# The first attention's turned outputs in the ring of score banks, and the expert layers' second half of tokens in two pieces

## The chip, the cores and the metric

One Trainium2 chip, all of its 8 cores. Each core runs the same program on its own data and writes its own output; the cores exchange nothing. Two cores share one of the four sequences: both compute its first attention, its first expert layer and its second attention in full, and each writes one half of the tokens of the last expert layer. The metric is the device time of the slowest core, in microseconds (us).

## The reference

The input is x, 4 sequences of 1024 tokens with 128 features (float32). Four residual steps follow each other, each on a layer-normalized x:

```python
x = x + attn_a(layernorm(x))   # 16 heads of 8, bias log(exp(-|pos_i - pos_j|) + 1e-8), projection with bias
x = x + ffn(layernorm(x))
x = x + attn_b(layernorm(x))   # 16 heads of 64, normalized q and k, 2 null keys, ALiBi, causal
x = x + ffn(layernorm(x))      # same weights as above

def ffn(x):                    # x: tokens of one sequence
    g = (relu(x @ gate_w1.T + gate_b1) @ gate_w2.T + gate_b2).mean(over tokens)   # 8 numbers
    mW1, mW2 = W1 + sum_e g[e] * TW1[e], W2 + sum_e g[e] * TW2[e]
    mb1, mb2 = b1 + g @ Tb1, b2 + g @ Tb2
    return gelu(x @ mW1.T + mb1) @ mW2.T + mb2
```

The gate is a mean over all 1024 tokens of a sequence. So no mixed weight is known before the gate's activations of every token are summed.

## The kernel before, in words

The sequence lies as 8 tiles of 128 tokens (NT = 8). Every engine has its own program in each section (a Block); semaphores order them, and a section begins when all engines have ended the one before it.

**First attention** (`attend_a`, L788 on). The 16 heads are taken as 8 pairs (NPAIR) of 16 steps (STEPS), g = 0 to 127. In step g TensorE's program (L1180 on) holds two score matmuls (L1085) into a ring of three PSUM banks `psS`, two matmuls of maxima for step g + 14 (LEAD, L1093) into one of two buffers `psM`, and the values of step g - 4 (LAG, L1155) into `psO`. ScalarE takes each score bank as an exp (L992), in the order of the list `scored`, VectorE reduces each `psM` buffer to its maxima (L1006), in the order of the list `uses`. GpSimd multiplies some of the exps by `near` (L940), and splits the maxima of 8 steps into three bfloat16 parts (`split_max`, L925 to L931, in steps 1 and 9); TensorE turns these (`turn_max`, L1123, steps 4 and 12) in a bank of the `psS` ring, ScalarE copies them (L981), and SyncE sends them into `q` for the scores.

When the values of a pair are complete, ScalarE copies `psO` to `oT` (step 3 of the next pair, L973), GpSimd weighs it by `aa_back` (step 4, L945), and in step 7 (OUT) TensorE turns it (`turn_out`, L1130: four float32 matmuls of 36 columns, eight records) into a `psM` buffer, which takes a place in the order of the maxima. VectorE then takes the reciprocal of the row sums (L1024) and multiplies (L1028, twice) from that buffer (`normalize`). In step 9 (SPLIT) GpSimd splits the result in two float16 parts (`split_steps`, L875 and L876). Pair 7's output is turned behind the loop.

**Expert layer** (`ffn`, L322 on, twice: `project` true behind the first attention, false at the end). Tokens go in two halves, j = 0 and 1, of four tiles. VectorE computes moments (L413, L416) and variance (L421), ScalarE the root (L558), VectorE the reciprocal (L438) and the normalized tiles (L425). TensorE turns the tiles (L641) into `psT`, ScalarE copies them to `xnT` (L562), TensorE multiplies with the gate's weights (L646) into `psG`, and ScalarE takes the activation with its sum over the tokens (L568), `hsum[:, j]`. `expert_gates` (L661) multiplies these sums into a column, VectorE makes `mixer` of it (L451), and TensorE's `mix` (L684) adds the eight experts' weights, weighed, to the base weights. These base weights are put in PSUM by `base` (L655), `unread(n)` (L651) issues n float32 matmuls of 256 columns whose result nobody reads. In TensorE's order these two stand between the steps of the gate. `up` (L696) and `down` (L703) are the two layers of the expert; `down` writes `psD[j]`, `add_down` (L485) adds it to x. In the first layer (`project`), `add_down`, moments, variance and `normalize_twice` follow for each half: x is normalized for keys and values (`xn`, L425) and once more for queries (`xq`, L504 on VectorE, L605 on ScalarE), both are turned (L641) and copied to `xlT` (L608) and `xqT` (L612).

In the last layer GpSimd begins with `xmine`, the selection of the core's half of x (L539, L540, L542), and VectorE selects the same half of `xnT` (L472, L473).

**Between them** `out_b` (L2005 on) ends the second attention: its output tiles are turned, copied and multiplied with Wout into two banks (L1983), and `add` (L2000) adds each bank of four tiles to x. VectorE also takes moments, variance and the normalization of the first half there (L2043 to L2055), ahead of the second addition.

## Time and profile before

| | |
|---|---|
| median of 3 runs | 577.72 us (577.71 to 579.13) |
| the profiled execution | 577.5 us |
| its span, slowest core | 575.7 us (cores: 572.2 to 575.7) |
| TensorE matmuls busy | 535.0 us, 93% |
| VectorE | 435.3 us, 76% |
| ScalarE | 416.6 us, 72% |
| GpSimd | 280.6 us, 49% |
| mean granted TensorE clock | 0.982 of full |

The sections begin at about 0 (projection of the first attention), 28 (first attention, its steps from 45 to 206), 210 (first expert layer), 256 (second attention), 552 (second expert layer). The profile is of one execution, on the slowest core. A line of the timeline merges like instructions that follow each other, so its duration is that of the group (x8: eight of them). Instructions overlap by about 0.1 us, and the ends of matmuls are modelled. The bracket at its end gives the idle time before it and what released it. PE is TensorE, PEld its weight loads, DVE VectorE, ACT ScalarE, POOL GpSimd; a q behind a name is the engine's sequencer.

### The profile page before, as it was taken

To read this page: it belongs to the slowest core of one execution; us is meant where nothing else is said; L and a number is where in the kernel's file an instruction comes from. 1 tells how busy PE (TensorE), PEld (TensorE's weight loads), DVE (VectorE), ACT (ScalarE), POOL (GpSimd) and SP (SyncE) were. 2 spreads that over 40 slices of the span, in tenths; PEclk is the share of its full clock that TensorE was granted. 3 is DMA by queue.
4 is the path that set the end of the run, shared out by engine and by line. 5 is a ranking of instruction groups with operands and counts; after the bars stand their busy time and mean duration, and the time that the engine had idled before them with its cause. 6 is when DMAs were issued, how large, how long until landed. Compare 5 with 4: busy or idle time off the path is not lost. (4 is left out here: it accounts for less than half of the span.)

```text
span 575.7 us, 16583 instructions; the slowest of 8 cores (572.2 to 575.7 us)
## 1 busy us (share of the span) xinstructions
PE 535.0 (93%) x6603; PEld 339.5 (59%) x6603; DVE 435.3 (76%) x781; ACT 416.6 (72%) x827; POOL 280.6 (49%) x387
## 2 busy tenths in 40 slices
PE   3999999999999998999889999998989899999987
PEld 2433333333333345674456898895459688989864
DVE  4599999999999115159986998966986799896361
ACT  2607998898899833448855889896995488989742
POOL 5124645755664530107834566663880356656130
PEclk9999999999999999999987999998999799999999
DMA  4422112211201029004540000002144000000440
GB/s 114 153 53 65 36 17 50 68 42 44 66 3 45 3 75 330 35 1 96 129 114 18 3 3 4 4 3 65 30 122 110 2 4 4 3 4 3 146 149 19
DMA packets 30301, 32.17 MB, mean 56 GB/s; under 512 B 7309, under 2 KB 24983, under 8 KB 29599
## 3 DMA queue, kind: packets, MB, share of 16 engines
q1 hardware_dynamic: 30057, 30.91, 19.6%
q8 instruction: 54, 0.88, 0.7%
q10 hardware_dynamic: 168, 0.20, 0.2%
q14 instruction: 22, 0.18, 0.1%
HBM read 21.73 MB, written 1.84 MB: 41 GB/s over the span
## 5 line engine op out<-in xcount | busy, mean ns | idle before, releaser
L992 ACT ACTIVATE aa_prob<-aa_psS 128x512 f32<-128x512 f32 x256 | 138.8, 597 | 20.7 <-PE aa_psS L1085 17.8
L1006 DVE TENSOR_REDUCE aa_mx<-aa_psM 128x2 f32<-128x1024 f32 x128 | 148.4, 1217 | 4.7 <-PE aa_psM L1093 4.5
L1871 ACT ACTIVATE tb_hi<-b_psS 128x512 f16<-128x512 f32 x144 | 88.1, 612 | 31.2 <-PE b_psS L1765 25.8
L1923 POOL TENSOR_TENSOR tb_lo<-tb_full,tb_hi 128x512 f16<-128x512 f32 x64 | 73.9, 1157 | 71.2 <-ACT tb_full L1871 70.5
L1398 DVE TENSOR_REDUCE tb_nm<-b_psM 128x1 f32<-128x512 f32 (+7 forms) x128 | 92.0, 751 | 11.6 <-PE b_psM L1375 10.3
L1764 PE MATMUL b_psS<-tb_qa,tb_ka 128*128 128x128 f16 x576 | 89.6, 222 | 2.4 <-DMA tb_qb<-tb_turned 0.6
L1765 PE MATMUL b_psS<-tb_qb,tb_kb 94*128 94x128 f16 x576 | 89.3, 222 | 0.0
L1871 ACT ACTIVATE tb_full<-b_psS 128x512 f32<-128x512 f32 x144 | 88.3, 613 | 0.0
L1085 PE MATMUL aa_psS<-aa_q,aa_k 51*128 51x512 bf16 x256 | 80.6, 382 | 4.5 <-ACT aa_prob L992 3.6
L1093 PE MATMUL aa_psM<-aa_k,aa_q 48*128 48x512 bf16 x256 | 72.8, 382 | 0.0
L1944 DVE TENSOR_TENSOR tb_lo<-tb_full,tb_hi 128x512 f16<-128x512 f32 x80 | 56.0, 700 | 17.6 <-ACT tb_full L1871 17.1
L1799 PE MATMUL b_psO<-tb_v,tb_hi 128*128 128x65 f16 x576 | 66.5, 194 | 0.9 <-POOL tb_lo L1923 0.9
L1801 PE MATMUL b_psO<-tb_v,tb_lo 128*128 128x65 f16 x576 | 66.7, 194 | 0.0
L1800 PE MATMUL b_psO<-tb_v,tb_hi 128*128 128x64 f16 x576 | 66.4, 192 | 0.0
L940 POOL TENSOR_TENSOR aa_prob<-aa_prob,aa_near 128x256 f32<-128x256 f32 x64 | 46.5, 732 | 37.3 <-ACT aa_prob L992 37.3
L1764 PEld LDWEIGHTS b_psS<-tb_qa,tb_ka 128*128 128x128 f16 x576 | 55.7, 99 | 5.6 <-ACT tb_full L1871 3.5
L1765 PEld LDWEIGHTS b_psS<-tb_qb,tb_kb 94*128 94x128 f16 x576 | 57.1, 99 | 0.3 <-issue 0.3
L1799 PEld LDWEIGHTS b_psO<-tb_v,tb_hi 128*128 128x128 f16 x576 | 54.2, 98 | 4.5 <-ACT tb_full L1871 1.0
L1373 PE MATMUL b_psM<-tb_kc,tb_qb 91*128 91x512 f16 x192 | 51.7, 342 | 2.6 <-DVE tb_nm L1398 1.4
L1800 PEld LDWEIGHTS b_psO<-tb_v,tb_hi 128*128 128x128 f16 x576 | 53.0, 98 | 0.8 <-issue 0.3
L1801 PEld LDWEIGHTS b_psO<-tb_v,tb_lo 128*128 128x128 f16 x576 | 53.0, 97 | 0.0
L1085 PEld LDWEIGHTS aa_psS<-aa_q,aa_k 51*128 51x128 bf16 x256 | 17.1, 94 | 44.6 <-ACT aa_prob L992 37.4
(266 smaller groups left out, 1095.6 us busy)
## 6 DMA issues: line engine op xcount, KB each, us to landing
tw<-in_tw_dram SPq DMA_DIRECT2D x2, 2048.0 KB, 13.3
perm<-in_perm_dram SPq DMA_DIRECT2D x8, 256.0 KB, 2.9
tb_kb<-tb_ka SPq DMA_DIRECT2D x8, 256.0 KB, 3.8
tb_ka<-tb_ka SPq DMA_DIRECT2D x8, 256.0 KB, 3.7
tb_qa<-in_tw_dram SPq DMA_DIRECT2D x1, 2048.0 KB, 10.4
tb_ka<-in_tw_dram SPq DMA_DIRECT2D x1, 2048.0 KB, 15.7
parts<-pa_parts SPq DMA_DIRECT2D x3, 512.0 KB, 2.9
tb_qb<-tb_qa SPq DMA_DIRECT2D x6, 256.0 KB, 3.2
```

Of the source, the lines that this page charges most:

```text
L992: nc.scalar.activation(prob[:, g % RING, h, :], psS[n % 3][:], ACT.Exp).then_inc(exp_done, 1)
L1006: v.tensor_reduce(mx[:, part, :, tile], buffer_of(("max", u))[:].rearrange("p (h q) -> p h q", h=2), AX.X, ALU.max, negate=True).then_inc( ...
L1085: mm.matmul(psS[n % 3][:], head(k, rows[h], i * 2 + h, kb * P, (kb + 1) * P), head(q, rows[h], i * 2 + h, half * 512, half * 512 + 512), s ...
L1093: return mm.matmul(buffer_of(("max", u))[:, h * 512:h * 512 + 512], head(q, qk_rows[h], p * 2 + h, qb * P, (qb + 1) * P), head(k, qk_rows[ ...
L1398: ins = v.tensor_reduce(nm[:, q:q + 1], M[:, col:col + (q + 1) * P], AX.X, ALU.max, negate=True)
L1764: m.matmul(out, row("ka", P, n, *keys), row("qa", P, n, *queries), start=True, stop=False)
L1765: ins = m.matmul(out, row("kb", B_ROWS, n, *keys), row("qb", B_ROWS, n, *queries), start=False, stop=(q != kb))
L1799: m.matmul(out, hi[:, r, cols], v1, start=False, stop=False, skip_group_check=True)
L1800: m.matmul(out[:, 0:DB], hi[:, r, cols], v2, start=False, stop=False, skip_group_check=True)
L1801: ins = m.matmul(out, lo[:, r, cols], v1, start=False, stop=(q == kb), skip_group_check=True)
L1871: a.activation(to[:, r, :], psS[(par + u) % 2][:], ACT.Exp).then_inc(s["exp_done"], 1)
L1923: p.tensor_tensor(lo[:, r, :], full[:, r, :], hi[:, r, :], ALU.subtract).then_inc(s["lo_pool"], 1)
```

## The change

**First attention.** For pairs 0 to 5 the output is turned into a bank of the `psS` ring instead of a `psM` buffer: its place is in `scored`, behind the scores of step 7, not in `uses`. ScalarE copies its 144 columns to a new tile `turned`. VectorE takes the reciprocal from there in step 8 (INVERT), behind that step's maximum. GpSimd does the two multiplications in step 9, ahead of the split. Pair 6 goes through `psM` as before, and pair 7 behind the loop. `take_out` has no wait for the turn of the pair before it any more.

**Expert layers.** The second half of the tokens is two pieces of two tiles (PIECES). Normalization, turn, copy, gate matmul, activation and its sum go by pieces; the third gate matmul writes the first columns of `psG` again, behind the activation of the first half. The factor 1/L of the mean goes from `hwide` to the row gates. TensorE's `base(1, 0)` and `base(1, 1)` now both stand behind the gates, and the `unread` between turn and gate is gone. `down` of the second half writes two banks, and in the first layer each piece is added and gets its moments by itself. At that layer's end TensorE's `unread` behind the second half's turns go from 2 + 4 to 2. In the last layer GpSimd's selections wait for all three activations.

**`out_b`.** The second half of the product goes to two banks, its additions are by pieces, and the moments of tiles 4 and 5 are taken between them; the last layer takes those of tiles 6 and 7 only.

```diff
+PIECES = ((0, NT // 2), (NT // 2, 3 * NT // 4), (3 * NT // 4, NT))
...
+        def wide(x, p):
+
+            return x[:, PIECES[p][0] * P:PIECES[p][1] * P]
...
+        def turned_at(p):
+
+            return (psT[:, 0:W], psT[:, W:W + W // 2], psT[:, W // 2:W])[p]
...
+        def gated_at(p):
+
+            return (psG[:, 0:W], psG[:, W:W + W // 2], psG[:, 0:W // 2])[p]
...
+                    for p in range(j, 2 * j + 1):
+                        scale(p, xn, rstd, s["xn_ready"])
...
+                    dve.wait_ge(s["relu"], len(PIECES))
+                    v.scalar_tensor_tensor(out=hwide[:], in0=hsum[:, 0:1].broadcast_to([P, P]), scalar=hsum[:, 1:2],
+                                           in1=hsum[:, 2:3].broadcast_to([P, P]), op0=ALU.add, op1=ALU.add)\
+                     .then_inc(s["hwide"], 1)
...
+                def add_down_piece(p):
+                    a, z = PIECES[p]
+                    dve.wait_ge(s["mb2_added"], 2)
+                    dve.wait_ge(s["down"], p + 1)
+                    x = t["x"][:, 0, a:z, :]
+                    v.tensor_tensor(x, x, psD[p % 2][:, 0:W // 2].rearrange("p (t e) -> p t e", e=D), ALU.add)\
+                     .then_inc(s["x_done"], 1)
+                    dve.wait_ge(s["x_done"], p + 1)
+                    moments(a, z)
...
+                        scale(2, xn, rstd, s["xl_ready"])
+                        dve.wait_ge(s["xl_ready"], 3)
...
+                add_down(0)
+                if project:
+                    dve.wait_ge(s["x_done"], 1)
+                    moments(*PIECES[0])
+                    variance(0, s["var_b"])
+                    normalize_twice(0)
+                    add_down_piece(1)
+                    add_down_piece(2)
+                    variance(1, s["var_b"])
+                    normalize_twice(1)
...
+                    pool.wait_ge(s["relu"], len(PIECES))
...
+                copy_xn(2)
                 gate(1)
+                gate(2)
...
+                    for p in range(3):
+                        pe.wait_ge(s["relu"], p + 1)
+                        ins = m.matmul(psU[1][:, 0:1], gw2rep, hsum[:, p:p + 1], start=(p == 0), stop=(p == 2))
...
                 def down(j, i):
-                    at, k = (j, i) if project else divmod(i, H // 2)
+                    at, k = (0, i) if project and j == 0 else divmod(i, H // 2)
+                    if project and j:
+
+                        at = 1 - at
+                        if at == 0:
+                            pe.wait_ge(s["x_done"], 1)
                     out = psD[at][:, k * P:(k + 1) * P]
                     for f in range(FB):
                         ins = m.matmul(out, u[:, j, f, i * P:(i + 1) * P], mw2[:, f * P:(f + 1) * P],
                                        start=(f == 0), stop=(f == FB - 1))
-                    if i == H - 1 or not project and i == H // 2 - 1:
+                    if i == H - 1 or (j or not project) and i == H // 2 - 1:
                         ins.then_inc(s["down"], 1)
...
-                for j in range(2):
-                    if project:
-                        pe.wait_ge(s["x_in"], j + 1)
-                    turn(xn, s["xn_ready"], j, psT, s["xn_turned"])
-                    if j == 0:
-                        base(0, 0)
-                        base(0, 1)
-                    else:
-                        unread(1)
-                    gate(j)
-                    base(1, j)
-                    if j == 0 and project:
-                        unread(2)
+                turn_piece(xn, s["xn_ready"], 0, s["xn_turned"])
+                base(0, 0)
+                base(0, 1)
+                gate(0)
+                if project:
+                    unread(2)
+                    pe.wait_ge(s["x_in"], 2)
+                turn_piece(xn, s["xn_ready"], 1, s["xn_turned"])
+                turn_piece(xn, s["xn_ready"], 2, s["xn_turned"])
+                gate(1)
+                gate(2)
+                base(1, 0)
+                base(1, 1)
...
-                    for j in range(2):
-                        turn(xn, s["xl_ready"], j, psT, s["xl_turned"])
-
-                        unread(2)
-                        turn(xq, s["xq_ready"], j, psG, s["xq_turned"], 1 + 2 * j)
-                        unread(4)
+                    turn_piece(xn, s["xl_ready"], 0, s["xl_turned"])
+                    unread(2)
+                    turn(xq, s["xq_ready"], 0, H, psG[:, 0:W], s["xq_turned"], 1)
+                    unread(4)
+                    turn_piece(xn, s["xl_ready"], 1, s["xl_turned"])
+                    turn_piece(xn, s["xl_ready"], 2, s["xl_turned"])
+                    turn(xq, s["xq_ready"], H, NT, psG[:, W:L], s["xq_turned"], 3)
+                    unread(2)
...
+    INVERT = 8
...
-        if at == OUT and i > 0:
+        if at == OUT and i == NPAIR - 1:
             out.append(("out", i - 1))
         return out
+
+    def out_behind(g):
+
+        i, at = divmod(g, STEPS)
+        return i - 1 if at == OUT and 0 < i < NPAIR - 1 else None
...
+        if out_behind(g) is not None:
+            scored.append(("out", out_behind(g)))
...
+        def weighed(o, i, h):
+
+            to = t["o_a"][:, :, i * 2 + h, :].rearrange("p (c f) e -> p f c e", f=2)
+            return (to, o[:, :, 2 * h:2 * h + 2, 0:DA].rearrange("p c f e -> p f c e"),
+                    rsum[:, :, 2 * h:2 * h + 2].rearrange("p c f -> p f c").unsqueeze(3)
+                    .broadcast_to([P, 2, NT // 2, DA]), ALU.mult)
...
                 if at == SPLIT and 0 < i < NPAIR - 1:
-                    pool.wait_ge(use_done, number["out", i - 1] + 1)
+                    pool.wait_ge(inverted, whole_of(i - 1) + 1)
+                    for h in range(2):
+                        g_.tensor_tensor(*weighed(by_column(turned), i - 1, h)).then_inc(inverted, 1)
+                    pool.wait_ge(inverted, whole_of(i))
...
+                if out_behind(g) is not None:
+                    n = taken["out", out_behind(g)]
+                    act.wait_ge(s_ready, n + 1)
+                    if out_behind(g) > 0:
+                        act.wait_ge(inverted, whole_of(out_behind(g)))
+                    nc.scalar.activation(turned[:], psS[n % 3][:, 0:NT // 2 * 4 * VG], ACT.Copy).then_inc(exp_done, 1)
...
+                if at == INVERT and 0 < i < NPAIR - 1:
+                    dve.wait_ge(exp_done, taken["out", i - 1] + 1)
+                    if i > 1:
+                        dve.wait_ge(inverted, whole_of(i - 1))
+                    v.reciprocal(rsum[:], by_column(turned)[:, :, :, DA]).then_inc(inverted, 1)
...
+                ringed = ("out", i) in taken
+                if ringed:
+                    n = taken["out", i]
+                    pe.wait_ge(exp_done, n - 2)
+                    to = psS[n % 3]
+                else:
+                    pe.wait_ge(use_done, number["out", i] - 1)
+                    to = buffer_of(("out", i))
...
+                if out_behind(g) is not None:
+                    turn_out(out_behind(g))
...
+        out.add_piece(dve, 1).then_inc(f["norm_step"], 1)
+        dve.wait_ge(f["norm_step"], 4)
+        for i in range(*PIECES[1]):
+            ins = v.bn_stats(stats[:, i, :], t["x"][:, 0, i, :])
+        ins.then_inc(f["norm_step"], 1)
+        dve.wait_ge(f["norm_step"], 5)
+        for i in range(*PIECES[1]):
+            v.bn_aggr(mv[:, i, :], stats[:, i, :])
+        out.add_piece(dve, 2).then_inc(s["out_added"], 1)
...
-            banks = [t["psM0"][:, i * 512:(i + 1) * 512] for i in range(2)]
+            banks = [t["psM0"][:, i * 512:(i + 1) * 512] for i in range(2)] + [t["psM1"][:, 0:512]]
```

## Rows read from the trace of the kernel before

**Rows 1.** Stretches, one pair: us, busy us of each engine, clock, DMA share, GB/s.

```profile
89.10:109.10 20.00, 19.41 (x235) 7.25 (x234) 19.23 (x22) 17.87 (x36) 12.06 (x21) 1.00 0.19 41
```

**Rows 2.** Timeline around step 7 of a pair: start, us, engine, line, instruction, count.

```profile
93.84 1.08 PE L1130 MATMUL aa_psM<-aa_pick,aa_oT 128*128 128x36 f32 x8
...
94.96 0.26 DVE L1024 RECIPROCAL aa_rsum<-aa_psM 128x16 f32<-128x16 f32 x1 [0.31 <-PE aa_psM L1130]
...
95.28 5.52 ACT L992 ACTIVATE aa_prob<-aa_psS 128x512 f32<-128x512 f32 x10 [1.04 <-PE aa_psS L1085]
...
95.64 2.36 DVE L1006 TENSOR_REDUCE aa_mx<-aa_psM 128x2 f32<-128x1024 f32 x2
```

**Rows 3.** Timeline, maxima in the middle of a pair, and scores of the last pair.

```profile
98.12 9.13 DVE L1006 TENSOR_REDUCE aa_mx<-aa_psM 128x2 f32<-128x1024 f32 x8
...
99.39 0.10 PEld L1093 LDWEIGHTS aa_psM<-aa_k,aa_q 48*128 48x128 bf16 x2
...
196.30 0.39 PE L1085 MATMUL aa_psS<-aa_q,aa_k 51*128 51x512 bf16 x1
...
197.41 0.39 PE L1085 MATMUL aa_psS<-aa_q,aa_k 51*128 51x512 bf16 x1
```

**Rows 4.** Timeline, GpSimd around steps 4 to 9, and TensorE's turn of maxima.

```profile
89.81 1.28 POOL L945 TENSOR_TENSOR aa_oT<-aa_oT,aa_back 128x512 f32<-128x512 f32 x1
...
96.05 0.43 POOL L876 TENSOR_TENSOR opart<-o,opart 128x128 f16<-128x128 f32 x1
...
98.36 0.19 POOL L925 CAST aa_mparts<-aa_most 128x8 bf16<-128x8 f32 x1 [1.89 <-DVE aa_most L1017]
...
99.16 0.20 POOL L931 TENSOR_TENSOR aa_mparts<-aa_mrest,aa_mparts 128x8 bf16<-128x8 f32 x1
...
100.50 0.23 PE L1123 MATMUL aa_psS<-identb,aa_mparts 128*128 128x128 bf16 x1
```

**Rows 5.** Groups by form (us busy, mean ns), and timeline of the first layer's gate.

```profile
L592 ACT ACTIVATE f_mw<-f_psD 128x256 f32<-128x256 f32 x4 | 1.5, 384 | 2.1 <-PE f_psD L684 2.1
...
222.83 1.11 DVE L425 TENSOR_SCALAR f_xn<-x,norm_mv,norm_rstd 128x128 f32<-128x128 f32 x4
...
226.56 0.69 ACT L568 ACTIVATE f_hrelu<-f_psG,gb 128x512 f32<-128x512 f32 x1 [1.22 <-PE f_psG L646]
...
227.23 0.55 PE L661 MATMUL f_psU<-f_hsum,gmix 128*128 128x1 f32 x4
...
227.90 0.29 DVE L451 SCALAR_TENSOR_TENSOR f_mixer<-gmix,f_psU,f_maskb 128x64 f32<-128x64 f32 x1 [0.16 <-PE f_psU L661]
```

**Rows 6.** Timeline of the first expert layer's end and the next section's start.

```profile
248.13 0.65 DVE L485 TENSOR_TENSOR x<-x,f_psD 128x512 f32<-128x512 f32 x1
...
250.14 0.17 DVE L421 TENSOR_SCALAR norm_var<-norm_mv 128x4 f32<-128x4 f32 x1
...
254.22 1.89 PE L651 MATMUL f_psU<-w,identf 128*128 128x256 f32 x8
...
254.42 0.78 ACT L612 ACTIVATE xqT<-f_psG,wb_norm_b,wb_norm_g 128x512 f32<-128x512 f32 x1 [0.69 <-PE f_psG L641]
...
256.41 0.67 PE L1435 MATMUL b_psM<-wb_big,xqT 128*128 128x512 f32 x1 [0.30 <-PEq L401]
```

**Rows 7.** Timeline around the second expert layer's gate, and durations of line 425.

```profile
551.06 0.69 DVE L2000 TENSOR_TENSOR x<-x,b_psM 128x512 f32<-128x512 f32 x1 [0.63 <-PE b_psM L1983]
...
558.98 0.55 PE L661 MATMUL f_psU<-f_hsum,gmix 128*128 128x1 f32 x4
...
L425 DVE TENSOR_SCALAR f_xn<-x,norm_mv,norm_rstd x16: 338/340/347, 218.4 to 252.0; 128x128 f32<-128x128 f32 x16
...
L425 DVE TENSOR_SCALAR xlT<-x,norm_mv,norm_rstd x4: 333/604/761, 554.0 to 555.2; 128x128 f32<-128x128 f32 x4
```

**Rows 8.** Stretches in the second attention, columns as in rows 1.

```profile
290.00:292.00 2.00, 1.16 (x16) 0.70 (x13) 1.32 (x3) 1.74 (x3) 1.95 (x3) 0.99 0.55 133
...
292.00:294.00 2.00, 2.00 (x11) 1.01 (x9) 1.83 (x4) 0.75 (x1) 0.13 (x1) 0.50 0.83 202
```

More of the change, by code:

```diff
@@ L636, in project_out, with turn, turn_piece, gate @@
                     ins.then_inc(s["projected"], 1)
[L638 to L641 removed]
+                def turn(of, ready, a, z, to, turned, count):
+                    pe.wait_ge(ready, count)
+                    for i in range(a, z):
+                        ins = m.transpose(to[:, (i - a) * P:(i - a + 1) * P], of[:, i, :], t["identf"][:])
                     ins.then_inc(turned, 1)
[L644 to L646 removed]
+                def turn_piece(of, ready, p, turned):
+                    turn(of, ready, *PIECES[p], turned_at(p), turned, p + 1)
+                def gate(p):
+                    pe.wait_ge(s["xnT_copied"], p + 1)
+                    if p == 2:
+                        pe.wait_ge(s["relu"], 1)
+                    m.matmul(gated_at(p), t["gw1"][:], wide(xnT, p), start=True, stop=True).then_inc(s["gated"], 1)
                 def unread(n):
```

105 lines of the change are left out of this document (50 added, 55 removed).

## The prediction

> **What bounds the kernel now.** I read the table of cores first, then the page's busy shares, then the stretches that the diff touches: one pair of heads in the first attention, and in each expert layer the way from the normalized tokens to the mixed weights, and its end. The profiled execution took 577.5 us (span 575.7, so 1.8 around it), 0.2 below the median of 577.72.
>
> In one pair of the first attention (20.0 us) TensorE is busy 19.4 and VectorE 19.2 [rows 1], so the busy shares don't decide; the rows inside the pair do. Late in the stage, when VectorE has no maxima left, the score matmuls of two steps still start 1.11 us apart (196.30 and 197.41) [rows 3], the same distance as in steps with maxima. So TensorE's own program (scores, maxima, values) sets the step. VectorE needs 9.13 us for eight maxima, 1.13 from start to start: it is not the bound but falls behind, and once per pair a maximum's weights wait for it (99.39 where the scores of that step started at 99.29) [rows 3]. At the step of "out" TensorE spends 1.0 us on the turn (93.84 to 94.92), in which ScalarE runs dry for 1.04 [rows 2].
>
> The expert layers are serial: each engine's piece waits for the one before. There the chain of waits is read, not the shares.
>
> **First attention: the turned outputs.** The turn keeps its eight matmul records in its old place in TensorE's order, so its 1.0 us stays. What moves, for pairs 0 to 5:
> - VectorE loses the two multiplications; reciprocal and multiplications lie between 94.96 and 95.64, 0.68 us [rows 2]. Its next maximum has its scores at about 95.5 (TensorE works from 94.85, 0.6 us), so it can start 0.15 earlier, not 0.68. It then has to take the reciprocal, 0.26 us [rows 2], in the stretch in which it never pauses; a short instruction there moves the next by its length less 0.08, so by 0.17. Net +0.02: nothing.
> - ScalarE gains a copy of 144 columns, between its 0.38 for 256 columns [rows 5] and nothing: about 0.3. It becomes possible at 94.96 and ends at 95.25; ScalarE's next score comes at 95.28, its 1.04 us of idling being the cover [rows 2]. Without it the copy would cost 0.3 a pair, 1.8 in all.
> - Behind that copy are queued the exps of step 8, and TensorE's first score of step 9 (95.97 before) reuses its bank. It is free at 95.3, 0.7 ahead.
> - GpSimd gains two multiplications of 128x64 behind its waits. Nearest rows: 0.43 for 128x128 and 1.28 for 128x512 [rows 4]; I take 0.3 each, nearest the first. Queued behind them are the split of the output and the split of the maxima, for which TensorE's turn waits at 100.50. Now the latter runs from 98.36 to 99.36 [rows 4], over 1.1 ahead. With the reciprocal done at about 96.9, 0.6 of multiplications and 0.8 of output split give 98.4, which is no later than now.
>
> Sum of this part: 0. Bounds: if the reciprocal fits in at no cost, VectorE is 0.15 ahead and TensorE's late maxima go, 6 x 0.15 = 0.9 gained; if it costs its full 0.26 and is paid at the late maximum, 6 x 0.1 = 0.6 lost.
>
> **First expert layer, gate.** The second half now comes as two pieces of two tiles. Before, turn, copy, gate matmul and activation (from 226.56, its sum read out by 227.34) stood in series behind the four normalizations, 222.83 to 223.94 [rows 5]. With pieces, two tiles are there at 223.43, half a us earlier; a copy of 256 columns takes 0.38 [rows 5], an activation with its sum about 0.6 (0.69 for 512 columns, less 0.2, plus the reading), and the steps overlap: first copy 224.04 to 224.42 (0.15 to start a turn, 0.45 for it), second 224.52 to 224.90, gate matmuls from 224.47 and 224.95 (0.69 each to their end), activations to 225.8 and 226.4. ScalarE is thus 0.9 earlier, but TensorE has its own order: two base matmuls (of 256 columns, two records each) and one filler now stand behind both gates: TensorE can issue again at 225.48, and 6 records of 0.215 end at 226.77. The expert sum starts there instead of 227.23 [rows 5], and has three terms instead of two, 0.13 x 2 more. Mixer: 227.90 - 0.46 + 0.26, so **0.2 gained**.
>
> **First expert layer, end.** VectorE's chain for the second half gets longer: before, addition at 248.13, statistics, and the variance at 250.14 [rows 6]. After: two additions of 0.42, two rounds of statistics (0.47 and 0.25) and their waits, 2.5 us, variance at 250.63, **0.5 later**. It pays nothing by itself, since the pieces' products are there by 248 anyway. But the last wait is another: the section ended with TensorE's four fillers, 254.22 to 256.11, and the second attention began at 256.41 with a TensorE wait as releaser; ScalarE's last copy ended at 255.20 [rows 6]. After, with the distances as before behind the variance: normalized pieces at 252.35 and 252.95, scaled ones at 253.5, turned from 253.53 to 254.13 without the fillers that stood between, last copy to 254.94, two fillers to 255.0. Both engines end at 255.0: **1.1 gained**. Here stalls go (fillers), and the ScalarE copy is next, 0.1 behind.
>
> **Second expert layer.** The block before it now also takes the statistics of tiles 4 and 5. VectorE's last addition was 551.06 to 551.75 [rows 7]; it idled 0.6 before. First piece added from 550.4 (0.42), statistics 0.75, second piece from 551.5 to 551.9: the layer starts 0.2 later. VectorE's remaining statistics are two tiles, 0.5 shorter. ScalarE comes with its root 0.15 earlier. Then the big term: the four normalizations took 604 ns each here (median) and 340 in the first layer, where GpSimd was still [rows 7]; here it ran its selections of x. They are now held until all three activations, so I take 0.26 from start to start: pieces at 554.5 and 555.0 instead of 555.76. ScalarE's activation of the first half ends at 555.5 and is what is late next: copies to 556.1, gates from 555.91 and 556.43, activations to 557.8. TensorE: 556.86 + 6 x 0.215 = 558.15 for the expert sum instead of 558.98 [rows 7], less 0.26 for its third term: **0.5 gained**. The selections (4.4 us) now end near 562.3, and are wanted at 567.2: covered.
> GpSimd now works beside VectorE's mixer step. The rows show 1.8 times for a normalization beside GpSimd [rows 7]; on the mixer's 0.29 us [rows 5] that would be 0.2 and leave 0.3 of the 0.5. I take none, since only the normalization is shown slowed. The Trainium skill (GPSIMD Engine Reference, Key points) speaks against the move here: GpSimd shares its SBUF interfaces with VectorE, and contends also with instructions that have two SBUF inputs, which the mixer step has; by it the gain would be the 0.3. No row of before has such an instruction beside GpSimd in this layer.
>
> **Sum.** 0 + 0.2 + 1.1 + 0.5 = 1.8, less 0.1 for the reciprocals: 577.5 - 1.7 = 575.8 against the profiled execution, 576.0 against the median.
>
> **Rivals.**
> (A) The ring frees VectorE more than I reckon: the reciprocal hides, 0.9 more. For: VectorE never pauses over ten maxima, and TensorE waits for it [rows 3]. Against: the start after the turn is TensorE's. 575.1.
> (B) The gate pieces gain nothing and the mixer is slowed; only the tail is left, 0.9 to 1.1: 576.8. For: TensorE's order, not ScalarE, is last at the expert sum, so any more filler time eats it. Against: 0.46 of that order is plainly shorter.
> (C) TensorE's clock falls at the start of the second attention. Four fillers go, and what stands last is turns behind idling. For: at 292 to 294 the granted clock was 0.50 (1.2 GHz) after a stretch in which TensorE was busy 1.16 of 2 us [rows 8]; the projections after 256.41 run densely, so each us of them at half clock costs one. It decides if the clock falls before TensorE has taken up that work. 0 to 5.6 us of work are affected; at 3, 575.8 + 3 = 579. Against: at 256.41 TensorE had been idle only 0.30 us, and the fillers that stay keep it so within 0.1. The Trainium skill (TensorE: Matmul & The Clock Gate, Part 4) says that transposes don't count as busy for the clock in the way matmuls do; by it the turns at the end are no cover, and this case would come true.
> (D) The change doesn't do what it says: GpSimd's multiplications, on strided heads, cost over 0.8 us each instead of 0.3, the split of the maxima ends after 100.5, and TensorE waits in each of six pairs. At 1.28 each [rows 4] the wait would be about 1 us, 6 in all: 581. Against: 0.43 for twice the elements.
>
> **How the numbers follow.** Forecast 0.42, A 0.26, B 0.17, C 0.08, D 0.04, rest 0.03. A measurement of this kernel can tell about 0.3%, 1.73 us, from no change: below 575.99 is faster. My forecast lies on that edge, so half of it counts as faster (0.21), all of A, and a bit of the rest: 0.50. Same: half of the forecast, B and part of the rest, 0.40. Slower: C, unless short, D, and what the clock does elsewhere: 0.10. The range takes in A with 0.5 for the unknown costs, and on the other side no gain at all: 574.6 to 577.9.
>
> **What would show each step.** In the pair: maxima still 1.13 apart, the turn still followed by 1.0 us of ScalarE gap, now with a short copy in it, and ten steps still 1.11 apart; the window of a pair still 20.0 to 20.1. Split of the maxima before the turn by over half a us. First layer: the expert sum begins 0.4 to 0.5 earlier and the mixer 0.2 (both against the layer's start); after the addition that ends the first half, the variance comes 0.5 later and the next section's first matmul 1.1 earlier. Second layer: normalizations at 340 ns, expert sum 0.8 earlier less 0.2 of start. I am wrong if a pair's length changes by over 0.1, if the section's end is held by something other than TensorE's fillers, or if the granted clock at the second attention's start isn't full.

## The result, and the profile after

The changed kernel takes 576.71 us (median of 22 runs, 575.82 to 586.52); the kernel before, timed beside it, 578.64 (22 runs, 577.0 to 588.21). The ratio is 0.997, with a 95% interval of 0.996 to 0.998. The predicted 576.0 was 0.7 too low, inside its range. But that the sum came out near is luck: its first term, the first attention, was set at nothing and is a loss of 1.6 us, and against it stand a larger gain in the second expert layer than reckoned and less time at half clock, which was in no term. Ratios, and the table of cores at the end, leave out executions in which the cores of one die took over 1% longer at a lower granted clock; medians hold all.

The table of cores is read first again.

```profile
core 0: 570.6 us, clock 0.985
core 1: 571.9 us, clock 0.985
...
core 7: 574.7 us, clock 0.972
```

Cores 4 to 7 ran parts of this execution at a granted clock of 0.81, cores 0 to 3 not; so the stages are compared on core 1, which was also the slowest core of before's profile (575.7 us, level with core 3). It was so in the timed executions too: in 21 of the changed kernel's 22, cores 0 to 3 have a mean span of 571.5 us and cores 4 to 7 of 573.6. Of the 22 of before no core's clock is on record, so this ratio doesn't say what that stretch cost; the second comparison, below, is free of it and gives the same ratio. The lengths below are differences of the starts of the instructions named (the fourth: from the modelled end of the last output projection). In the first two stages all eight cores agree within 0.1 us, before and after; in the third, cores 4 to 7 of after took 28.2, at their lower clock.

| stage | before | after | predicted |
|---|---|---|---|
| first attention, first score to the first expert layer's first matmul | 164.7 | 166.3 (+1.6) | 0 (0.1 with the reciprocals) |
| from there to the mixer step | 17.8 | 17.5 (-0.3) | -0.2 |
| mixer step to the second attention's first matmul | 28.5 | 27.4 (-1.1) | -1.1 |
| last matmul before the second expert layer to its first mixing matmul | 9.0 | 8.2 (-0.8) | -0.5 |
| second attention's first matmul to the second mixer step, which holds the row above | 303.2 | 299.5 (-3.7) | -0.5 |

**First attention.** The timeline of after, core 1: start, us, engine, line, instruction, count, idle time before and its releaser.

```profile
73.44 1.08 PE L1224 MATMUL aa_psS<-aa_pick,aa_oT 128*128 128x36 f32 x8
93.81 1.08 PE L1224 MATMUL aa_psS<-aa_pick,aa_oT 128*128 128x36 f32 x8
...
94.93 0.29 ACT L1077 ACTIVATE aa_turned<-aa_psS 128x144 f32<-128x144 f32 x1 [0.72 <-PE aa_psS L1224]
...
95.25 5.61 ACT L1069 ACTIVATE aa_prob<-aa_psS 128x512 f32<-128x512 f32 x10
...
96.97 0.57 POOL L1028 TENSOR_TENSOR o<-aa_turned,aa_rsum 128x64 f32<-128x64 f32 x2 [3.03 <-DVE aa_rsum L1142]
...
97.98 0.43 POOL L953 TENSOR_TENSOR opart<-o,opart 128x128 f16<-128x128 f32 x1
98.00 0.42 DVE L1100 TENSOR_TENSOR aa_most<-aa_mx 128x8 f32<-128x8 f32 x1
...
98.35 3.48 DVE L1089 TENSOR_REDUCE aa_mx<-aa_psM 128x2 f32<-128x1024 f32 x3
...
99.61 0.10 PEld L1180 LDWEIGHTS aa_psM<-aa_k,aa_q 48*128 48x128 bf16 x2 [0.27 <-DVE aa_mx L1089]
...
100.73 0.23 PE L1210 MATMUL aa_psS<-identb,aa_mparts 128*128 128x128 bf16 x1
```

A pair now takes 20.37 us (73.44 to 93.81). Before, the turns of "out" started 20.10 apart; six pairs make 1.6. What the prediction said of ScalarE and of GpSimd's speed holds: the copy takes 0.29 in the old gap, the exps begin where they began [rows 2], the multiplications take 0.57 for two. The loss sits at 98.00. VectorE's combination of the eight maxima (line 1100, two SBUF inputs of 128x8) takes 0.42 here, next to GpSimd's output subtraction (line 953), which began 0.02 earlier; both end at 98.4. The next maximum follows 0.35 behind the combination's start; before it was 0.09 at a combination of 0.17. These 0.26 reach TensorE at the one maximum per pair for which it waits: it was 0.10 late before [rows 3], now it is 0.36 behind the step's scores (99.61 against 99.25). (GpSimd's subtraction reads two tiles of SBUF, as the combination does.) The operation grouped by its tile, in before and in after (lowest, median and highest ns):

```profile
L1017 DVE TENSOR_TENSOR aa_most<-aa_mx x16: 166/168/244, 38.5 to 187.7; 128x8 f32<-128x8 f32 x16
```

```profile
L1100 DVE TENSOR_TENSOR aa_most<-aa_mx x16: 166/169/426, 38.2 to 189.0; 128x8 f32<-128x8 f32 x16
```

The highest of before, 0.24, is one combination of the 16, the same one on every core, and it shows the same thing on a small scale. Timeline of before, core 1:

```profile
47.99 0.73 POOL L940 TENSOR_TENSOR aa_prob<-aa_prob,aa_near 128x256 f32<-128x256 f32 x1 [0.16 <-ACT aa_prob L992]
48.50 0.24 DVE L1017 TENSOR_TENSOR aa_most<-aa_mx 128x8 f32<-128x8 f32 x1
```

GpSimd's multiplication, with two SBUF inputs, had 0.22 us left when the combination began, and the combination ended 0.02 behind it.

**Expert layers.** The timeline of after on core 1 again, first layer's gate and end, then the second layer's gate.

```profile
224.13 1.11 DVE L437 TENSOR_SCALAR f_xn<-x,norm_mv,norm_rstd 128x128 f32<-128x128 f32 x4
...
228.04 0.72 PE L708 MATMUL f_psU<-f_hsum,gmix 128*128 128x1 f32 x6
...
228.87 0.29 DVE L465 SCALAR_TENSOR_TENSOR f_mixer<-gmix,f_psU,f_maskb 128x64 f32<-128x64 f32 x1 [0.69 <-PE f_psU L708]
...
249.06 0.40 DVE L507 TENSOR_TENSOR x<-x,f_psD 128x256 f32<-128x256 f32 x1
...
251.55 0.17 DVE L433 TENSOR_SCALAR norm_var<-norm_mv 128x4 f32<-128x4 f32 x1
...
254.91 1.03 PE L698 MATMUL f_psU<-w,identf 128*128 128x256 f32 x4
255.11 0.78 ACT L653 ACTIVATE xqT<-f_psG,wb_norm_b,wb_norm_g 128x512 f32<-128x512 f32 x1 [0.35 <-PE f_psG L682]
...
256.24 1.10 PE L1531 MATMUL b_psM<-wb_big,xqT 128*128 128x512 f32 x2 [0.30 <-PEq L414]
...
554.73 1.74 POOL L575 TENSOR_SCALAR f_xmine<-x,wb_pick 128x512 f32<-128x512 f32 x1 [5.31 <-ACT f_hrelu L604]
...
555.77 0.29 DVE L465 SCALAR_TENSOR_TENSOR f_mixer<-gmix,f_psU,f_maskb 128x64 f32<-128x64 f32 x1 [0.75 <-PE f_psU L708]
...
556.51 0.66 DVE L492 TENSOR_TENSOR f_gb<-tb,f_g 128x32 f32<-128x32 f32 x1
```

From the normalizations to the expert sum it is 3.91 us, 0.49 less than the 4.40 of [rows 5]; the third term costs 0.16 of that. In the layer's end VectorE reaches the variance 2.49 behind the addition, 0.48 later than the 2.01 of [rows 6], and the last fillers and ScalarE's last copy both end at 255.9. In the second layer the four normalizations are back at 342 ns (604 before, [rows 7]); the mixer step beside GpSimd's selection kept its 0.29. Another VectorE operation, the product of bias and gate, is held from its usual 0.17 to 0.66 there, and nobody waits for it.

### The profile page after: what moved, and what is told of

Same layout as the page of the kernel before. It is cut to its first block and busy times, and to the rows that moved or that the text cites. A ratio compares the mean times of both kernels' runs of the same rounds, so it can differ in the third digit from the quotient of the medians.

```text
span 574.7 us, 16595 instructions; the slowest of 8 cores (570.6 to 574.7 us)
## 1 busy us (share of the span) xinstructions
PE 537.4 (94%) x6599; PEld 340.4 (59%) x6599; DVE 434.1 (76%) x771; ACT 420.7 (73%) x840; POOL 283.5 (49%) x399
```

## Experiments

In the first session (the ring alone, the expert layers alone, GpSimd's part one step later for the first time, the held selections) the mean granted clock was at most about 0.94 on nearly all cores of every kernel, that of before too; these times are compared only among themselves.

### The ring alone

```diff
+                if out_behind(g) is not None:
+                    turn_out(out_behind(g))
...
+                    nc.scalar.activation(turned[:], psS[n % 3][:, 0:NT // 2 * 4 * VG], ACT.Copy).then_inc(exp_done, 1)
```

The kernel before with every edit to the first attention and no other.

> The kernel before with the first attention's part of the change alone. My theory: it costs time. In the profile of after VectorE's small minimum of line 1100 took 0.42 us instead of 0.17 where GpSimd's subtraction ran beside it, VectorE is saturated from there on, and each of six pairs is 0.26 longer: a pair of 20.36 us instead of 20.10, and 1.6 us more from the first score to the end of the stage; total +1.6 (0.3% slower). Rival, my prediction's step: 0 (pair 20.10).

Measured: ratio 1.0023 (1.0007 to 1.0039), which is 1.3 us of 587. Its first attention took 166.3 us on every core, the stages behind it what they took before (17.8 and 28.5). The loss belongs to the first attention's part alone.

### The expert layers alone

```diff
+PIECES = ((0, NT // 2), (NT // 2, 3 * NT // 4), (3 * NT // 4, NT))
```

The kernel before with all other edits, its first attention untouched.

> The kernel before with the expert layers' and out_b's part alone. Theory: pairs of 20.10; first layer's gate 0.3 earlier, its end 1.1 earlier, second layer 0.5 earlier, so 1.9 less in those stages, total 575.8 against 577.7 or less. If what shortened the second attention in the profile of after (the cores with full clock came to 571.3) belongs to this part, 3 to 4 us less.

Measured: 584.93 us in the profiled execution, and no ratio. Its stages can be read: 164.8, 17.5 and 27.4 us on core 1, that is 0, -0.3 and -1.1 to the kernel before. So the parts add up, and the two halves of the change don't touch each other.

### GpSimd's part one step later

```diff
-    SPLIT = 9
+    SPLIT = 10
```

The changed kernel, with GpSimd's two multiplications and the output split issued at step 10 of the pair, behind the split of the maxima, not ahead of it. Run twice, in two sessions.

> After, with GpSimd's multiplications and split of the output one step later (SPLIT 10 instead of 9), so behind the split of the maxima instead of ahead of it. Theory (GpSimd beside VectorE's minimum costs the 0.26): the minimum takes 0.17 again, the pair is 20.10, total 1.6 less than after. Rival (the reciprocal in VectorE's saturated stretch costs it): the pair stays at 20.36. Rival (ScalarE's copy costs it): the same, 20.36.

> The changed kernel with GpSimd's multiplications and output split one step later (at step 10), again. Theory: GpSimd's two-input subtraction no longer lies beside VectorE's combination of the eight maxima, which goes back from 0.42 to 0.17 us, and the pair to 20.10 us; first attention 164.7 us as before the change, whole 1.6 us under the changed kernel, ratio to before 0.995 to 0.997 (2.3 of 578 from the parts). Rival (the first result of it was chance): no better than the changed kernel.

Measured: ratio 0.995 (0.9932 to 0.9968) in the first session, from three executions; in the second 574.23 us and 0.9951 (0.9929 to 0.9973), where the changed kernel itself had 0.9971 (below). Timeline of the second run, core 1:

```profile
73.61 1.08 PE L1224 MATMUL aa_psS<-aa_pick,aa_oT 128*128 128x36 f32 x8
93.72 1.08 PE L1224 MATMUL aa_psS<-aa_pick,aa_oT 128*128 128x36 f32 x8
...
97.91 0.17 DVE L1100 TENSOR_TENSOR aa_most<-aa_mx 128x8 f32<-128x8 f32 x1
97.99 3.48 DVE L1089 TENSOR_REDUCE aa_mx<-aa_psM 128x2 f32<-128x1024 f32 x3
...
98.20 0.19 POOL L1002 CAST aa_mparts<-aa_most 128x8 bf16<-128x8 f32 x1 [4.34 <-DVE aa_most L1100]
...
99.17 0.57 POOL L1028 TENSOR_TENSOR o<-aa_turned,aa_rsum 128x64 f32<-128x64 f32 x2
...
100.18 0.43 POOL L953 TENSOR_TENSOR opart<-o,opart 128x128 f16<-128x128 f32 x1
```

The same GpSimd instructions are there with the same durations, only not beside line 1100: the combination is back at 0.17, the pair at 20.11, the first attention at 164.7 to 164.8 on all cores. All of the 1.6 us came back, so nothing else in the ring costs anything, and nothing in it gains.

### The same neighbour put into the kernel before

Moving work could still have changed something else. So the neighbour (GpSimd's two-input work beside the combination) alone was added to the kernel before, without a ring, into a spare tile that nothing reads.

```diff
+        pad = sb("aa_pad", [P, 4, NT, 2, DA], F16)
...
+                    (_, (hi, o)), _ = split_steps(i - 1)
+                    for n in range(4):
+                        g_.tensor_tensor(pad[:, n], o, hi, ALU.subtract)
```

> The kernel before, its own turned outputs, with four more GpSimd subtractions of 128x128 (two SBUF inputs, into a spare tile that nothing reads) behind the output split of six pairs, so that one of them lies beside VectorE's combination of the maxima (98.03 in the trace of before). Theory (GpSimd's two-input work beside VectorE's two-input instruction is the whole of the lost 1.6): combination 0.42 us instead of 0.17, pair 20.36 instead of 20.10, first attention 166.3 instead of 164.7, whole 1.5 us slower, with no ring at all. Rival (the ring of score banks costs it: TensorE's program got another place in it): pair stays 20.10, 164.7.

Measured: 577.1 us, ratio 0.9995 (0.9974 to 1.0015), first attention 164.7: no loss, so the expectation missed. The trace says why (core 1):

```profile
95.42 1.58 POOL L956 TENSOR_TENSOR aa_pad<-o,opart 128x128 f16<-128x128 f32 x4
...
96.90 0.17 DVE L1021 TENSOR_TENSOR aa_most<-aa_mx 128x8 f32<-128x8 f32 x1
```

The last subtraction began 0.3 us ahead of the combination and ended at 97.00, 0.1 behind its start, and so within the 0.17 that the combination takes by itself; it didn't hold it. (The four also lay beside two maxima from PSUM, with no effect: these kept their 1.22.) With one copy of 0.25 us ahead, the last subtraction begins just before the combination:

```diff
+                    g_.tensor_copy(pad[:, 4], o)
                     for n in range(4):
```

> The kernel before with a GpSimd copy and four GpSimd subtractions into a spare tile behind the output split of six pairs. In the run with four subtractions alone the last of them started 0.3 us ahead of VectorE's combination of the maxima and ended 0.1 us behind its start, and the combination still took 0.17 us; here the last one starts 0.02 to 0.05 us ahead of it, as the subtraction does in the changed kernel. Theory (what the combination waits for is GpSimd's instruction that has just begun, to its end): combination 0.4 us in these six pairs, mean of 16 at 0.26 to 0.27, pair 20.36, first attention 166.2 to 166.3. Rival (the ring costs the 1.6, not the neighbour on GpSimd): combination 0.17, pair 20.10, 164.7.

Measured: 579.06 us, ratio 1.0027 (1.0013 to 1.0041). First attention 165.9 to 166.0 us on seven cores, a pair 20.31; 166.3 on core 1.

```profile
96.11 1.58 POOL L957 TENSOR_TENSOR aa_pad<-o,opart 128x128 f16<-128x128 f32 x4
...
97.35 0.36 DVE L1022 TENSOR_TENSOR aa_most<-aa_mx 128x8 f32<-128x8 f32 x1
97.64 3.48 DVE L1011 TENSOR_REDUCE aa_mx<-aa_psM 128x2 f32<-128x1024 f32 x3
...
98.90 0.10 PEld L1098 LDWEIGHTS aa_psM<-aa_k,aa_q 48*128 48x128 bf16 x2 [0.21 <-DVE aa_mx L1011]
```

The combination ends when the subtraction beside it ends (97.71 and 97.69), and TensorE is late at the same place. With the old turned outputs, and no ring, the loss is there. The two kernels differ by one copy on GpSimd that shifts the rest by 0.25 us; that is worth 1.2 us in the first attention (1.6 by the ratio to before), in a kernel of 578. It is less than the changed kernel's 1.6 because the combination is held by 0.2 a pair, not by 0.26: the subtraction beside it had begun 0.06 earlier.

The traces of all runs agree on what decides. In 316 cases, over the 112 profiled cores, a combination began when a two-input GpSimd instruction beside it had 0.15 us or more left, and each ended 0.02 to 0.03 behind that instruction's end. In 818 cases less than 0.14 was left, and each took its own 0.17. So it is the end of GpSimd's instruction that counts, and how long before it the combination begins.

The same was tried with copies, which have one SBUF input.

```diff
+                    for n in range(6):
+                        g_.tensor_copy(pad[:, n], o)
```

> The same with six GpSimd copies (one SBUF input each) in the place of the subtractions; they end about 0.2 us behind the start of VectorE's combination. Theory (a one-input instruction of GpSimd holds VectorE's two-input instruction back as well): combination 0.3 to 0.4 us, first attention up to 1.5 us longer. Rival (only two inputs on GpSimd do it): 0.17 us and 164.7.

The copies came closer together than reckoned (six in 1.48 us, from 94.57) and had ended at 96.05 when the combination began at 96.07. It took 0.17, the first attention 164.8, and neither reading is tested. Whether a copy on GpSimd holds it stays open at this place.

### The held selections

```diff
+                    pool.wait_ge(s["relu"], 2)
```

The kernel before, with GpSimd's selections of x in the second expert layer held until both activations of the gate.

> Before, with one edit: in the last expert layer GpSimd's selections of x wait for both activations of the gate. Theory: the four normalizations of line 425 take 1.11 us together instead of 1.71, the gate's mixer step comes 0.6 earlier, total 0.6 less; the selections end 4.4 us after the activation and stay covered. Rival (mixer step and small sums slowed by GpSimd beside them): 0.3 less or nothing.

Measured: no ratio here either, so it goes by the trace. Line 425 in the ring-only kernel, which has the old second layer, and here, both on core 1:

```profile
L425 DVE TENSOR_SCALAR xlT<-x,norm_mv,norm_rstd x4: 334/606/766, 561.8 to 563.0; 128x128 f32<-128x128 f32 x4
```

```profile
L425 DVE TENSOR_SCALAR xlT<-x,norm_mv,norm_rstd x4: 340/340/345, 562.5 to 563.3; 128x128 f32<-128x128 f32 x4
...
567.48 0.39 DVE L451 SCALAR_TENSOR_TENSOR f_mixer<-gmix,f_psU,f_maskb 128x64 f32<-128x64 f32 x1 [0.23 <-PE f_psU L662]
```

The group of four shrinks from 1.71 us to 1.11, the copy behind it is released 0.6 earlier; the mixer step beside the moved selection takes 0.39 instead of 0.29. From the layer's statistics to its first mixing matmul it is 7.43 us (560.50 to 567.93) against 7.93 (559.84 to 567.77): 0.5 of the second layer's 0.8 is this one wait.

### Fewer fillers in the first layer's end

```diff
-                        unread(2)
+                        unread(0 if j else 2)
...
-                        unread(4)
+                        unread(2 if j else 4)
```

The kernel before with the fillers of the change (two behind the second half's turns instead of six), and VectorE's chain as it was.

> The kernel before with two fillers less in the end of the first expert layer: none between the last two turns and two behind them, VectorE's pieces unchanged. Theory: the fillers alone were the last wait, ScalarE's last copy is next (it ended 0.9 us before them), so the way from the layer's mixer to the second attention's first matmul goes from 28.5 to 27.4 to 27.7 us with VectorE's chain 0.5 shorter than in the change: 0.8 to 1.1 gained. Rival: the end was held by VectorE's chain, and the fillers went along: 28.5 stays. Rival 2: without them TensorE's clock falls below 0.9 in the first 4 us of the second attention, which gives the gain back.

Measured: 575.24 us, ratio 0.9969 (0.9949 to 0.999); from the mixer to the second attention's first matmul 27.2 us on all cores. So the fillers alone give 1.3, a bit more than expected, and VectorE's pieces cost 0.15 of it (27.37 us in the changed kernel, 27.22 here). Then the changed kernel without its last two fillers, GpSimd's work at step 10:

```diff
                     turn(xq, s["xq_ready"], H, NT, psG[:, W:L], s["xq_turned"], 3)
-                    unread(2)
```

> The changed kernel with the GpSimd work at step 10 and without the last two fillers of the first expert layer. Theory: fillers and ScalarE's last copy end within 0.1 us, so at most 0.1 is gained (27.3 or 27.4 us from the mixer to the second attention stays or becomes 27.2), and the clock stays at 1.00 in the second attention's first 10 us, since TensorE idles for under 1 us: as fast as the version with them, ratio to before 0.995 to 0.997. Rival: the clock falls to 0.50 there for 3 us or more, and the second attention is 1.7 us or more longer on every core than its later stretches at half clock account for.

The profiled execution took 575.88 us, with 27.3 us in that stage: nothing gained, since ScalarE's copy is as late as the fillers were. But the timed runs had a median of 583.14 and a ratio of 1.012 (1.0097 to 1.0142, from three executions). In 6 of these 7 runs two or more cores had a mean granted clock below 0.95; in those of before beside it, 8 of 23. The profiled execution shows no such core. At the new section's start its clock is full on six cores, but not on cores 3 and 4, which are also its slowest (574.1 and 574.0 us, the others 568.3 to 572.0). Core 1, then core 3:

```profile
254.00:258.00 4.00, 3.06 (x7) 1.44 (x8) 1.13 (x2) 1.84 (x3) 0.39 (x1) 1.00 0.38 66
254.94 1.10 PE L1530 MATMUL b_psM<-wb_big,xqT 128*128 128x512 f32 x2 [1.11 <-PEq L414]
...
254.00:258.00 4.00, 3.15 (x4) 1.51 (x5) 0.45 (x1) 1.15 (x2) 0.39 (x1) 0.57 0.07 17
254.85 2.04 PE L1530 MATMUL b_psM<-wb_big,xqT 128*128 128x512 f32 x2 [1.11 <-PEq L414]
```

(Stretch, us, busy us and count of TensorE, its weight loads, VectorE, ScalarE and GpSimd, granted clock, DMA share, GB/s; then TensorE's first matmuls of the section.) On both cores the granted clock was 0.50 (1.2 GHz) for 3.4 us, from 254.6 and from 255.9, and the section's first four matmuls took 3.3 us instead of 1.8, so about 1.5 us were lost there: the rival of the expectation, on two cores of eight. TensorE had idled 1.11 us ahead of the first matmul, on the cores that kept the clock as on those that lost it; with the fillers it is 0.30. In the profiles of all kernels that keep two fillers here (48 cores), and of those that keep all six, no core falls at this place. That speaks for the last two fillers keeping the clock up, but it is one profiled execution: single falls of 3.4 us at odd places occur elsewhere too (core 4 of this one at 27.3). What brought the timed runs to 583 is open. The version that was meant to be a little better isn't.

### The remaining microsecond: both kernels again

The stages of after sum to 1.6 - 0.3 - 1.1 - 0.8 = -0.6 us, and the measured ratio stands for 1.7 less. Both kernels were run again.

```diff
 (no edit: the changed kernel, and in another session the kernel before)
```

> The changed kernel as it is, beside the kernel before on this chip. The stage lengths should repeat: first attention 1.6 us longer than before, first expert layer to the mixer 0.3 shorter, its end 1.2 shorter, second layer 0.8 shorter from the last matmul ahead of it: 0.7 shorter in all. My theory is that this 0.7 (0.1%) is what the change gives, and that the 0.3% measured first holds about a us of TensorE's clock in the second attention that has nothing to do with the change: ratio 0.998 to 0.999. Rival: the change itself shortens the stretches at half clock in the second attention: then the second attention is again shorter by 3 to 4 us than before's and the ratio is 0.997 or below.

> The kernel before itself, timed against itself and with another profile, to see what a null result looks like and how the second attention varies with nothing changed. Theory: its cores lose between 5 and 12 us to TensorE's clock in the second attention in this profile too, by chance of the run: the mean over the cores is nearer to the 8 to 9 us of the other kernels that share its second attention than to the 10.7 of its first profile; first attention 164.7, 17.8 and 28.5 us as before; ratio 1.000 within 0.002. Rival: the code before loses 10 to 12 us on nearly every core each time, and the changed one 7 to 8.5: then the change does shorten the second attention by 2 to 3 us.

Measured: the changed kernel 575.57 us, ratio 0.9971 (0.9956 to 0.9987), so it gains more than the 0.998 to 0.999 expected; the kernel before against itself 578.21 us, 1.0012 (1.0 to 1.0024), which says how far a null result may lie: 0.7 us. The stages repeat: 27.4 us in the third on all cores of the changed kernel, and 166.3 in the first on seven; on core 5 it is 168.4, as its clock was 0.50 for 3.4 us at 74.6. The stretches of the kernel before with nothing changed, core 2 and core 1 of one execution, columns as above:

```profile
300.00:312.00 12.00, 11.47 (x184) 8.49 (x183) 7.11 (x14) 2.54 (x8) 2.31 (x7) 0.71 0.10 24
394.00:404.00 10.00, 8.14 (x49) 4.03 (x48) 6.67 (x12) 5.12 (x11) 2.80 (x3) 0.83 0.41 95
440.00:460.00 20.00, 19.08 (x282) 16.03 (x280) 12.21 (x23) 8.07 (x21) 5.36 (x14) 0.74 0.09 21
...
300.00:312.00 12.00, 11.58 (x187) 8.60 (x184) 7.63 (x15) 4.50 (x12) 4.10 (x10) 0.72 0.10 24
394.00:404.00 10.00, 8.14 (x44) 3.89 (x41) 9.03 (x17) 6.57 (x14) 4.94 (x5) 1.00 0.39 96
440.00:460.00 20.00, 18.88 (x334) 15.71 (x332) 14.26 (x29) 10.07 (x24) 7.71 (x16) 0.83 0.01 3
```

The same kernel, the same stage: one core spends part of 394 to 404 at 0.50 (1.2 GHz), the other none, and in 440 to 460 one loses 5.2 us, the other 3.4. Summed over the second attention as (1 - granted clock) times the length of each stretch of 2 us, that core loses 11.9 us and this one 6.8, and their spans are 576.1 and 571.6. The mean over the eight cores of this execution is 9.6. Which of these a core gets differs by core and run. How often isn't the same in each kernel, though. Over the executions of the second session that the ratios use, each core's span and mean clock (all are above 0.97):

| kernel | cores | mean span | mean clock | cores at 0.982 or less |
|---|---|---|---|---|
| before | 224 | 572.81 | 0.9844 | 85 (38%) |
| changed | 80 | 571.17 | 0.9856 | 14 (18%) |
| changed, step 10 | 56 | 570.84 | 0.9838 | 34 (61%) |
| before, fewer fillers | 64 | 571.77 | 0.9838 | 36 (56%) |
| before, four subtractions | 64 | 572.64 | 0.9846 | 23 (36%) |

The mean spans are nearly the sum of two things. For the version at step 10: stages -2.2, clock (0.9844 - 0.9838) x 572 = +0.3, together -1.9; measured -1.97. Fewer fillers: -1.3 + 0.3 = -1.0; measured -1.04. The changed kernel: -0.6 - 0.7 = -1.3; measured -1.64. So of the rival in the expectation a part is true: the changed kernel spends less time at half clock, by some 0.7 us, not the 3 to 4 that one profile showed (303.2 to 299.5). The other sessions agree where they can: before has 36% and 44% of such cores in the third (of 120 and of 64), and the changed kernel 19% among cores 0 to 3 of the first comparison (16 of 84); its cores 4 to 7 all lie there, by their stretch at 0.81. Why edits ahead of the second attention move this share was not tested. By its stages the version at step 10 leads by 1.6; the clock gives half and more of that back, and the slowest core, which makes the time, is 0.9 ahead on average (572.4 against 573.4).

## Why the prediction was right, and where not

**First attention: wrong.** The step was "With the reciprocal done at about 96.9, 0.6 of multiplications and 0.8 of output split give 98.4, which is no later than now". The arithmetic is right to 0.05 us: multiplications from 96.97, the split of the output until 98.41. What failed is what was asked of it. It asked who waits for GpSimd, and found the split of the maxima in time for its turn (it was: the split had ended at 99.59, the turn came at 100.73). It didn't ask what lies beside GpSimd's instructions once they start 1.9 us later than in [rows 4] (97.98 for 96.05). There VectorE's combination stood, which ended at the maximum for which TensorE waits every pair [rows 3]. Both rows had been named, the contention was priced too ([rows 7], and the sentence of the Trainium skill, GPSIMD Engine Reference, Key points, on instructions with two SBUF inputs), and both were applied to the second layer's mixer step alone. By that sentence this place was the one to look at: the combination has two SBUF inputs, the maxima around it read PSUM. The trace agrees, at 0.42 us for 0.17 beside GpSimd's subtraction. The trace of before had it as well, in its one combination of 0.24 us. The runs add that the combination ends just behind GpSimd's instruction, so that only the time which that has left beyond 0.17 us is lost. The prediction's lower bound for this part (0.6 lost) was exceeded by 1.0, and its own sign of being wrong, a pair's length changed by over 0.1, was met: 20.10 to 20.37.

The net of the reciprocal (+0.02 a pair) and the covered ScalarE copy (0.3) both held: the version at step 10 has both and its pair takes 20.11. The rival that the ring frees 0.9 falls with the same run.

**First layer's gate: right**, 0.3 for 0.2. The expert sum came 0.49 earlier (0.46 reckoned), the third term cost 0.16, where 0.26 was taken.

**First layer's end: right** in mechanism and size, 1.1 for 1.1. It named the fillers as the last wait and ScalarE's copy as next; the run with fewer fillers shows both, the one without the last two shows that nothing more is to be had from them. VectorE's 0.5 later cost 0.15.

**Second layer: mechanism right, 0.8 for 0.5.** Normalizations at 342 ns as predicted, worth 0.5 alone. The rest should be the statistics of two tiles fewer and the pieces; no run takes these apart. The layer's start was set at 0.2 later and is 0.1: the first statistics come 1.17 behind the last matmul instead of 1.04. The mixer's slowdown, weighed and taken at nothing, was nothing in the changed kernel (0.29) and 0.1 with the old gate; the 0.2 was not seen at this place, though the step has two SBUF inputs: GpSimd's selection had begun 1.0 us before it.

**The clock.** Rival C, a fall at the second attention's start, didn't come in the changed kernel: the granted clock of 256 to 260 was 1.00 on all eight cores (TensorE busy 3.76 of 4 us on core 1). The sentence of the Trainium skill on transposes (TensorE: Matmul & The Clock Gate, Part 4), by which it would have come with four of six fillers gone, isn't borne out by that trace. But the mechanism is real: with the last two gone as well, two profiled cores of eight fell to 0.50 there and lost about 1.5 us each. The prediction's argument against C, that the fillers which stay keep TensorE's idling at 0.30, is what held. What the clock did, 0.7 us in the later stretches at half clock, was in no term of the sum.

So -1.7 was predicted as 0.1 - 0.2 - 1.1 - 0.5, and came as 1.6 - 0.3 - 1.1 - 0.8 - 0.7, with 0.4 unexplained, less than the 0.7 by which before differed from itself. That the total fits doesn't speak for the first term.

## What to carry to other kernels

When work moves to GpSimd or moves in time there, lay its new interval over VectorE's timeline and mark each VectorE instruction that reads two SBUF operands, or that has been seen slowed, and begins while GpSimd's instruction has long to run; asking who waits for GpSimd isn't enough. Look for a longest value far from the median among the old kernel's instructions of that kind: the price can stand there already. Then ask whether the slowed one ends in the single wait per round that TensorE really has, since 0.25 us there are paid every round. And when stage lengths don't sum to the measured difference, compare the mean clock of many runs' cores before looking for a mechanism, and read the clock of all eight cores, as a fall can show on two of them only.

## What the runs showed of the hardware

- VectorE's combination (two SBUF inputs of 128x8, 0.17 us alone) that began while a GpSimd instruction with two SBUF inputs had 0.15 us or more left ended 0.02 to 0.03 us behind that one's end, in all 316 cases of 14 profiled executions: 0.42 us beside the subtraction of the changed kernel, 0.36 beside the placed one, 0.24 once per core in before. With less than 0.14 left it took its own 0.17, in all 818 cases. Maxima over PSUM beside the same GpSimd instructions kept 1.22.
- GpSimd's instruction needn't have two tensor inputs to slow such a VectorE instruction, but there the end isn't the rule: the selections read one tile of SBUF (and one factor per partition), and the bias product that began 0.07 us behind one (556.44 and 556.51) took 0.66 instead of 0.17 and ended 0.84 ahead of it. The mixer step, with two SBUF inputs as well, took 0.39 for 0.29 when it began 0.46 behind the start of a selection (567.02 and 567.48), and its 0.29 when it began 1.04 behind. These are one place each; why was not tested.
- The second attention's loss to TensorE's clock differs between cores of one execution by up to 5 us (6.8 and 11.9 us with the same instructions), and the share of cores with the larger losses went from 38% to 18% and 61% by edits outside that stage.
- With the last two fillers ahead of the second attention gone, TensorE's granted clock fell to 0.50 for 3.4 us at its start on two of eight cores; with two left, on none of 48.
